# Stored stacks, gate product and maxima buffers in a convolution, attention and experts kernel

## The edit

Three things change. First, `project` stores queries and keys already stacked: [image, half of the heads, q or k, side, 48 rows, 4 x 512], in 12 transfers an image of 256 KB each (the terms that occur twice are stored twice), and `load_stacks` reads them in 8 transfers an image of 48 rows of 8 KB. For that the columns of the query and key weights are put in another order at setup. Second, the gate product has the gate weights, padded with zeros to 32 columns, as its stationary operand and the normed tokens as the moving one; its result is turned by one transpose in the next image, after a copy by ScalarE. The gates' softmax on VectorE moves from pair 0 to pair 1. Third, `mrow` has two buffers, each with its own semaphore.

```diff
 def load_stacks(sp, keep, b, half, q, k, loaded):
-    qk_v = keep.qk_dram.rearrange("b (o t) s (h d) n -> b o t s d h n", o=2, d=DK)
     pairs = slice(half * HEADS // 4, (half + 1) * HEADS // 4)
     for x in range(2):
-        for n, terms in enumerate(QK_TERMS):
-            for o, (part, dst) in enumerate(zip(terms, (q, k))):
-                row = x * SIDE + n * DK
-                sp.dma_start(dst[row:row + DK, pairs, :].bitcast(F32), qk_v[b, o, half, part][:, x::2, :])\
-                    .then_inc(loaded, 16)
+        for o, dst in enumerate((q, k)):
+            sp.dma_start(dst[x * SIDE:x * SIDE + SCORE_ROWS, pairs, :].bitcast(F32),
+                         keep.qk_dram[b, half, o, x].rearrange("r (y n) -> r y n", n=N)).then_inc(loaded, 16)
...
 # prepare_weights, vector: wq and wk (high and low part) and their bias rows
-            for i, dst in enumerate((keep.wq, keep.wk, keep.wv)):
-                nc.vector.tensor_copy(dst[0][:, :, :].rearrange("p k (h d) -> p k h d", h=HEADS), src)
+            for i, dst in enumerate((keep.wq, keep.wk)):
+                for half in range(2):
+                    for x in range(2):
+                        nc.vector.tensor_copy(by_rank(dst[0], half, x), heads_of(qkv_raw[:, :, :], half, x, i))
...
 # project, sync: store(b)
-                sp.dma_start(parts_v[b], parts[:, :, :, :].rearrange("p t s n -> p (t s) n").bitcast(F32))\
-                    .then_inc(s.parts_stored, 16)
+                for i in range(4):
+                    for n, terms in enumerate(QK_TERMS):
+                        sp.dma_start(parts_v[b, i % 2, i // 2, n], parts[:, i, terms[i // 2], :].bitcast(F32))\
+                            .then_inc(s.parts_stored, 16)
...
 # attend, sync: load_max (quad_max and scores take mrow[quad % 2] and mrow_loaded[quad % 2] likewise)
-                                     mrow[i * SQ:i * SQ + SQ // 2, part, :].bitcast(F32)).then_inc(s.mrow_loaded, 16)
+                                     mrow[quad % 2][i * SQ:i * SQ + SQ // 2, part, :].bitcast(F32))\
+                            .then_inc(mrow_loaded[quad % 2], 16)
...
 # attend, vector: quad_max
-                if past(b, 1) or quad > 0:
-                    dve.wait_ge(s.mrow_loaded, ROW_LOADS * unit)
+                if past(b, 1) or quad > 1:
+                    dve.wait_ge(mrow_loaded[quad % 2], ROW_LOADS * (QUADS // 2 * b + quad // 2))
...
 # attend, tensor: back, piece 3
-                    for t in range(NB):
-                        for k in range(KC):
-                            mm = pe.matmul(gate_ps[:, t, :], u2T[:, k, t * P:(t + 1) * P], keep.wgT[:, k, :],
+                    for k in range(KC):
+                        for t in range(NB):
+                            mm = pe.matmul(gateT_ps[t * EC:(t + 1) * EC, :], keep.wgT[:, k, :], u2T[:, k, t * P:(t + 1) * P],
                                            start=(k == 0), stop=(k == KC - 1))
-                    mm.then_inc(s.gate_done, 1)
+                    mm.then_inc(s.gateT_done, 1)
+            def turn_gates(b):
+                pe.wait_ge(s.gateT_ready, b + 1)
+                pe.transpose(gate_bank, gateT[:, :], keep.ident[:, :]).then_inc(s.gate_done, 1)
...
 # attend, tensor: step
+                if j == 0 and past(b, 2):
+                    turn_gates(b - 2)
...
 # attend, scalar: back
+                elif piece == 2:
+                    act.wait_ge(s.gateT_done, b + 1)
+                    nc.scalar.copy(gateT[:, :], gateT_ps).then_inc(s.gateT_ready, 1)
```

More of the change, by code:

```diff
@@ L44 @@
 QK_TERMS = [(0, 0), (1, 0), (0, 1)]
+RANKS = HEADS // 4
 SCORE_ROWS = len(QK_TERMS) * DK
@@ L49 @@
 ROWS = SCORE_ROWS + MAX_PARTS
+EC = P // NB
 def past(b, n):
@@ L179, in _ @@
             pool.memset(keep.pick[:, :, :], 0.0)
+            pool.memset(keep.wgT[:, :, :], 0.0)
             pool.memset(keep.mask[:, :, :, :], MASKED)
@@ L245, in _ @@
             dve.wait_ge(s_ld, LOADED)
-            for i, dst in enumerate((keep.wq, keep.wk, keep.wv)):
-                src = qkv_raw[:, :, :].rearrange("p k (h x) -> p k h x", h=HEADS)[:, :, :, i * DK:(i + 1) * DK]
-                nc.vector.tensor_copy(dst[0][:, :, :].rearrange("p k (h d) -> p k h d", h=HEADS), src)
-                row = qkv_row.rearrange("p (h x) -> p h x", h=HEADS)[:, :, i * DK:(i + 1) * DK]
-                last = nc.vector.tensor_copy(qk_rows[:, i, :].rearrange("p (h d) -> p h d", h=HEADS), row)
@@ L252, in _, with by_rank @@
[L252 to L256, removed]
+            def by_rank(t, half, x):
+                at = half * P + x * SIDE
+                return t[:, :, at:at + SIDE].rearrange("p k (d r) -> p k r d", r=RANKS)
@@ new lines, in heads_of @@
+            def heads_of(t, half, x, i):
+                return t.rearrange("p k (h x) -> p k h x", h=HEADS)[:, :, half * HEADS // 2 + x:(half + 1) * HEADS // 2:2,
+                                                                    i * DK:(i + 1) * DK]
+            for i, dst in enumerate((keep.wq, keep.wk)):
+                for half in range(2):
+                    for x in range(2):
+                        nc.vector.tensor_copy(by_rank(dst[0], half, x), heads_of(qkv_raw[:, :, :], half, x, i))
+                        nc.vector.tensor_copy(by_rank(qk_rows[:, i:i + 1, :], half, x),
+                                              heads_of(qkv_row.unsqueeze(1), half, x, i))
@@ new lines, in _ @@
+            v_raw = qkv_raw[:, :, :].rearrange("p k (h x) -> p k h x", h=HEADS)[:, :, :, 2 * DK:3 * DK]
+            v_row = qkv_row.rearrange("p (h x) -> p h x", h=HEADS)[:, :, 2 * DK:3 * DK]
+            nc.vector.tensor_copy(keep.wv[0][:, :, :].rearrange("p k (h d) -> p k h d", h=HEADS), v_raw)
+            link(nc.vector.tensor_copy(qk_rows[:, 2, :].rearrange("p (h d) -> p h d", h=HEADS), v_row))
+            for i, dst in enumerate((keep.wq, keep.wk)):
+                for half in range(2):
+                    for x in range(2):
+                        nc.vector.tensor_tensor(by_rank(dst[1], half, x), heads_of(qkv_raw[:, :, :], half, x, i),
+                                                by_rank(dst[0], half, x), ALU.subtract)
@@ L257, in _ @@
+            high, low = (part[:, :, :].rearrange("p k (h d) -> p k h d", h=HEADS) for part in keep.wv)
+            nc.vector.tensor_tensor(low, v_raw, high, ALU.subtract)
             dve.wait_ge(s_pe, 1)
@@ L263, in _ @@
                 nc.vector.tensor_copy(keep.g_wT[:, k, :], ps[:, 0, (2 * KC + k) * CI:(2 * KC + k + 1) * CI])
-            nc.vector.tensor_copy(keep.wgT[:, :, :].rearrange("p k e -> p (k e)"), ps[:, 1, 0:KC * E])
+            nc.vector.tensor_copy(keep.wgT[:, :, 0:E], ps[:, 1, 0:KC * E].rearrange("p (k e) -> p k e", e=E))
             nc.vector.tensor_copy(keep.b1T[:, :], ps[:, 2, 0:E * FB])
@@ L294, in project @@
     XS = 3
+    STORED = 16 * 4 * len(QK_TERMS)
     x_loaded = [sems.sem(f"x_loaded{i}") for i in range(XS)]
@@ L337, in project @@
         v_v = keep.v_dram.rearrange("b (t p) n -> b p t n", p=P)
-        parts_v = keep.qk_dram.rearrange("b t s p n -> b p (t s) n")
+        parts_v = keep.qk_dram.rearrange("b h o x (t r) (y n) -> b h o t x (r y) n", t=len(QK_TERMS), n=N)
         def steps(step):
@@ L375, in _ @@
                     store(b)
-            sp.wait_ge(s.parts_stored, 16)
+            sp.wait_ge(s.parts_stored, STORED)
             for half in range(2):
@@ L384, in _ @@
             sp.wait_ge(s.v_stored, 16 * B)
-            sp.wait_ge(s.parts_stored, 16 * B)
+            sp.wait_ge(s.parts_stored, STORED * B)
         @block.tensor
@@ L543, in queries_keys @@
                 if past(b, 1):
-                    act.wait_ge(s.parts_stored, 16 * b)
+                    act.wait_ge(s.parts_stored, STORED * b)
                 for i, bank in enumerate(QK_BANKS):
@@ L754, in attend @@
     v_loaded = [sems.sem(f"v_loaded{i}") for i in range(2)]
-    names = ("minus_ones mx_clear s1_done max_done max_step mrow_ready mrow_loaded s2_done e_done masked pv_done "
+    mrow_loaded = [sems.sem(f"mrow_loaded{i}") for i in range(2)]
+    names = ("gateT_done gateT_ready minus_ones mx_clear s1_done max_done max_step mrow_ready s2_done e_done masked pv_done "
              "oT_ready oq_done o_step o_read x1b_loaded aT_done aT_ready y_done t2_ready t2_step mv2_ready rstd2_step rstd2_ready "
@@ L767, in attend @@
         mxT = m.sb("mxT", [P, SQ])
-        mrow = m.sb("mrow", [P, MAX_PARTS, SQ], F32R)
+        mrow = [m.sb(f"mrow{i}", [P, MAX_PARTS, SQ], F32R) for i in range(2)]
         prob = m.sb("prob", [P, SLOTS, FILLS, N])
@@ L783, in attend @@
         gate = m.sb("gate", [P, NB, E])
+        gateT = m.sb("gateT", [P, P])
         s1_ps = m.psum("s1_ps", [P, 2, 512])
@@ L787, in attend @@
         back_ps = m.psum("back_ps", [P, 2, 512])
-        gate_ps = back_ps[:, 0, 0:NB * E].rearrange("p (t e) -> p t e", e=E)
+        gateT_ps, gate_bank = back_ps[:, 0, 0:P], back_ps[:, 1, 0:P]
+        gate_ps = gate_bank.rearrange("p (t e) -> p t e", e=EC)[:, :, 0:E]
```

(30 more changed lines are left out.)

## What the kernel has to compute

```python
x = conv_nonlocal(x)      # theta, phi, g of 64 channels; softmax(theta phi) g; batch norm; + x
t = to_tokens(x)          # [16, 512, 256]
u = layernorm(t)
qkv = u @ w_qkv + b_qkv   # 16 heads, each [q 16 | k 16 | v 16]
scores = einsum('bhqd,bhkd->bhqk', q, k) * 16 ** -0.5        # causal
t = t + softmax(where(causal, scores, -inf)) @ v @ w_out + b_out
u2 = layernorm(t)
S = softmax(u2 @ Wg.T)                                       # 8 experts
G, I = top_k(S.swapaxes(1, 2), 128)                          # 128 tokens an expert and image
t = t.at[I].add(G * (gelu(u2[I] @ W1 + b1) @ W2 + b2))
out = from_tokens(t)
```

## Where the time went without the edit

| quantity | value |
|---|---|
| time, median of 3 runs | 2279.2 us (2272.34 to 2280.76) |
| the profiled execution's own time | 2270.24 us |
| its span | 2268.2 us |
| busy: PE, DVE, ACT, POOL | 2037.2 (90%), 1295.0 (57%), 990.4 (44%), 718.3 us (32%) |
| bytes moved by DMA | 230.46 MB, 102 GB/s over the span |

### Profiler output for the unedited kernel

The page is one execution under the profiler, slowest core; times in us unless marked ns, Lnnn a source line. Parts: engine busy times, 40 slices in busy tenths (PEclk is TensorE's granted clock), DMA queues, the critical chain, the costliest instruction groups (busy, mean ns, idle before and its releaser), DMA issues. The chain is left out here.

```text
span 2268.2 us, 40383 instructions
## 1 busy us (share of the span) xinstructions
PE 2037.2 (90%) x13479; PEld 1502.5 (66%) x13479; DVE 1295.0 (57%) x2906; ACT 990.4 (44%) x1698; POOL 718.3 (32%) x1058
## 2 busy tenths in 40 slices
PE   6999999778998998989898997199999999999996
PEld 3667666544555555555555554188888988989885
DVE  3666566455666666666666662755555555454543
ACT  1455445314444444444444443155445354454530
POOL 3232223122222222222222222224344443544422
PEclk9999999856778777778878778599999999999997
DMA  2354455756656556566666531313243342433257
GB/s 61 137 170 148 168 181 166 179 123 93 105 98 111 102 95 104 86 102 106 114 98 105 104 62 47 102 22 73 56 82 68 61 89 39 84 66 63 49 126 217
DMA packets 162441, 230.46 MB, mean 102 GB/s; under 512 B 24333, under 2 KB 90390, under 8 KB 162327
## 3 DMA queue, kind: packets, MB, share of 16 engines
q1 hardware_dynamic: 136404, 194.47, 37.5%
q0 software_dynamic: 24576, 33.57, 9.2%
q10 hardware_dynamic: 1348, 0.93, 0.1%
HBM read 127.20 MB, written 100.66 MB: 100 GB/s over the span
## 5 line engine op out<-in xcount | busy, mean ns | idle before, releaser
L1050 ACT ACTIVATE prob<-s_ps 128x512 f32<-128x512 f32 x640 | 370.4, 598 | 465.1 <-PE s_ps L926 460.1
L1068 DVE TENSOR_REDUCE pmax<-s_ps 128x4 f32<-128x512 f32 x640 | 421.6, 685 | 241.8 <-PE s_ps L910 239.3
L1215 POOL TENSOR_SCALAR_AFFINE_SELECT prob<-prob 128x256 f32<-128x256 f32 (+1 forms) x640 | 232.6, 364 | 647.8 <-ACT prob L1050 640.6
L899 PE MATMUL s_ps<-k_stack,q_stack 48*128 48x512 f32 (+3 forms) x1024 | 350.1, 442 | 89.3 <-DVE pmax L1068 69.5
L899 PEld LDWEIGHTS s_ps<-k_stack,q_stack 48*128 48x128 f32 x1024 | 200.2, 240 | 298.4 <-DVE pmax L1068 209.2
L926 PE MATMUL s_ps<-q_stack,k_stack 50*128 50x256 f32 (+3 forms) x1024 | 383.3, 448 | 2.2 <-ACT prob L1050 2.2
L1452 PE MATMUL out_ps<-w_part,h_part 128*128 128x256 f32 x3072 | 366.5, 280 | 10.5 <-DVE out_part L1597 10.5
L1436 PE MATMUL h_ps<-exT_part,w_part 128*128 128x512 f32 x1536 | 362.9, 396 | 9.3 <-DVE exT_part L1552 6.9
L1452 PEld LDWEIGHTS out_ps<-w_part,h_part 128*128 128x128 f32 x3072 | 358.9, 189 | 12.0 <-DVE out_part L1597 11.9
L1396 POOL DMA_INDIRECT acc<-out,rows x128 | 206.0, 1609 | 418.3 <-DVE out L1600 312.4
L1436 PEld LDWEIGHTS h_ps<-exT_part,w_part 128*128 128x128 f32 x1536 | 288.9, 190 | 72.2 <-DVE exT_part L1552 7.6
(11 more groups left out here) (194 smaller groups left out, 2505.4 us busy)
## 6 DMA issues: line engine op xcount, KB each, us to landing
qk_dram<-qk_parts SPq DMA_DIRECT2D x16, 2048.0 KB, 7.3
q_stack<-qk_dram SPq DMA_DIRECT2D x192, 128.0 KB, 9.8
k_stack<-qk_dram SPq DMA_DIRECT2D x192, 128.0 KB, 10.3
v_dram<-v_out SPq DMA_DIRECT2D x16, 1024.0 KB, 5.0
v<-v_dram SPq DMA_DIRECT2D x16, 1024.0 KB, 11.5
w_raw<-in_W SPq DMA_DIRECT2D x16, 1024.0 KB, 5.7
x_in<-in_x SPq DMA_DIRECT2D x16, 512.0 KB, 5.7
acc<-x1b SPq DMA_DIRECT2D x16, 512.0 KB, 2.9
```

Source lines behind the costliest of these rows:

```text
L899: pe.matmul(s1_ps[:, x, col:col + (t + 1) * P], qst[slot][rows, pair, t * P:(t + 1) * P], kst[slot][rows, pair, 0:(t + 1) * P], start=(col ...
L1050: nc.scalar.activation(prob[:, j % SLOTS, f, :], s2_ps[:, (j * FILLS + f) % 2, :], ACT.Exp, scale=DK ** -0.5).then_inc(s.e_done, 1)
L1068: nc.vector.tensor_reduce(pmax[:, j % UNIT, f * NB:(f + 1) * NB], s1_ps[:, (j * FILLS + f) % 2, :].rearrange("p (k n) -> p k n", n=P), AX. ...
L1215: nc.gpsimd.affine_select(out=block, in_=block, compare_op=ALU.is_ge, fill=0.0, base=0, pattern=[[0, len(cols)], [1, P]][2 - len(block.sha ...
```

## A guess before measuring

TensorE was taken to bound projection and attention, the latter at a poor clock. About 28 us of waits and 45 us of clock, less perhaps 4 us drain, 2 or 3 us setup and 6 us transposes, left about 60: 2220 us, range 2165 to 2268.

## Timing with the edit

Run time went up by 29.4%.

| kernel | median | runs | ratio to the kernel before |
|---|---|---|---|
| before | 2279.98 us | 2272.34 to 2281.78 | |
| changed | 2948.88 us | 2947.73 to 2949.78 | 1.2942 (95% interval 1.2912 to 1.2972) |

The account below looks back on a forecast made before the run.

Parts of the forecast that it names:

- 12 stores of 3 MB instead of one of 2 MB are hidden: Projection: 12 stores an image, 3 MB rather than 2 MB, hidden while TensorE-bound, adding perhaps 4 us where the stage drains.
- the 6 or 7 forecast with the setup's copies: Stage before the attention: perhaps 4 us at the drain, plus two or three microseconds of strided copies in the setup.
- the 4 us for the drain: End of the projection stage: the 12 larger stores an image add perhaps 4 us.
- The way to the other side: Projection: stores land late, 15 images wait about 3 us each, clock falls, attention's low stretches move; about 2310 us; slower 0.09.
- The second buffer for maxima would free about 28 us: Attention: of VectorE's 3.6 us wait an image for maxima loads, some half reaches TensorE, about 28 us in all.
- Two low stretches of the clock an image: Attention: set off by the 8-column gate product and the maxima wait; if half goes, about 45 us over 16 images.
- The new gate product would take about the same time as the old: Attention: 128 columns per matmul, about the same time as before, plus one transpose and one small copy.
- TensorE sets the pace in the attention: Attention: TensorE sets the pace, busy nine tenths of the time, at a granted clock of 0.77.
- 8 contiguous loads: Attention: maxima loads queue behind 8 transfers rather than 24 of 128 KB an image; no separate time term.

## Looking back

### Why the prediction was wrong

The forecast was 2220 us; the kernel took 2949 us. The main cause is the shape of the new stores: the destination of each has the two sides as its slowest dimension (the outermost index of its addresses), so that it runs on 2 of the 16 DMA engines, at 51 GB/s instead of up to 380, and ScalarE waits 703 us in all for the buffer to come free. The share of DMA in such a stretch was 13.1%, which is the share of 2 engines. With each store split by side, and nothing else changed, the kernel took 2230 us. The kernel before, with its one store of 128 partitions cut in two, took 2680 us where the first of the two had 122 partitions (2 x 61), and 2292 us where it had 120.

- **The step that failed: that 12 stores of 3 MB instead of one of 2 MB are hidden while TensorE bounds the projection, and cost some 4 us where the stage drains.** I costed the bytes and the number of stores and took the old rate over for them. The rate was the thing that changed: 3 MB took about 60 us, not the 11 us that the old rate gives (2 MB landed in 7.3 us). An image takes TensorE about 25 us, so 60 us cannot be hidden. The stage before the attention grew by 748.7 us. With the stores split by side they are hidden: the projection kept its 25.2 us an image. Even so the stage grew by 18.6 us, against the 6 or 7 forecast with the setup's copies: near the end ScalarE waited once, 8.3 us, for stores, and behind the projection TensorE waited 18.7 us instead of 8.6 us before the attention could start. So the 4 us for the drain were too few by themselves.
- **The way to the other side named the right wait with the wrong size.** The prediction's strongest way to a slower kernel had ScalarE wait about 3 us in each of 15 images for the store to land. It waited in each of 15 images, 46.9 us. Its words "the clock of the projection falls with it" also came true (0.64 to 0.73 instead of 1.00), but its time, 2310 us, left the rate of the stores nearly as it was. It also said that the attention's low stretches of the clock might only move elsewhere; for the one behind the gate product that came true, as told below.
- **The second buffer for maxima would free about 28 us.** The number held: the buffer alone made the attention stage 30.8 us shorter and the kernel 2249.9 us instead of 2274.7. Its make-up held less well. The 28 us were to be wait alone, half of VectorE's 57.3 us, and a low stretch of the clock was to come on top. TensorE's idle time fell by 19 us (79.6 to 60.6), a third of the 57.3 us, and the mean clock of the attention rose from 0.75 to 0.77. The 30.8 us hold both.
- **Two low stretches of the clock an image, half of which would go, for 45 us.** The link between the 8-column gate product and the fall of the clock behind it held: in each of the first 14 images the granted clock was down to 0.50 to 0.60 within 4 us of the old product, and with the 128-column product it was 1.00 in the 8 us behind it. The size did not hold. With that product alone the kernel took 2270.4 us, against 2274.7 us before (ratio 0.9945 to 1.0001), and the mean clock of the attention went from 0.75 to 0.76: the clock fell at other places instead. Buffer and gate product together made the attention 28.5 us shorter, no more than the buffer alone.
- **The new gate product would take about the same time as the old.** It took less, 0.64 us instead of 1.95 us an image, and 9.0 instead of 29.6 us in the attention. But none of it showed by itself: with the new product alone TensorE was busy 21 us less in the attention and idle 21 us more. Its waits for the stacks of queries and keys grew from 7.2 to 26.6 us, and VectorE's wait for the maxima from 57.3 to 90.4 us. So "TensorE sets the pace in the attention" was true only in part: where TensorE came earlier, it found the stacks not yet loaded.
- **The attention stage gained nearly what was forecast, for another reason.** It became 68.3 us shorter. With split stores it became 55.9 us shorter, and about 27 us of these go with the stacked layout and its 8 contiguous loads (862.6 us of attention with the 24 loads as before, 835.2 us with the 8), which the forecast mentioned but gave no term: TensorE waited 26.1 us for stacks with the 24 loads and 4.1 us with the 8. That fits the 20 us saved on the gate product showing only once the loads are faster; a kernel with the 8 loads and the old gate product was not run, so this share is argued and not shown. Why the attention of the changed kernel is another 12 us shorter than with split stores (822.8 against 835.2 us), with the same code in that stage, stays open: TensorE is idle for 66 us in both, and the difference lies in its busy time (754 against 768 us, at a mean clock of 0.79 against 0.78).

The rule behind the main cause stands in the Trainium skill, page "DMA: Bandwidth & Descriptors", section "Why a DMA increments its semaphore by 16 and not by 1": a transfer uses the largest number of engines up to 16 that divides the slowest dimension of both sides. The measured rates for slowest dimensions of 2 and of 122 (51 and 50 GB/s) agree with 2 engines, and the time with 120 (15 engines by the rule) stays within 1% of the old one. An estimate by that rule was open before the run: 2 engines instead of 16 make the 11 us of a store eight times as long, 88 us, far beyond the 25 us of an image. Measured were about 60 us.

### What to carry to other kernels

When a layout in DRAM changes, cost a transfer by the slowest dimension of both its patterns as well as by its bytes, and split it where an outer dimension is short and cannot be merged: two transfers on all engines beat one on two. In a profile the sign is a long wait for a DMA while the DMA share stays at one or two tenths and the rate runs flat. Ask of every forecast that a store is "hidden" by how much its time would have to grow to show. Here a factor of two would have been enough, by an estimate from the changed kernel's trace: of the 70.6 us of an image the store held 64.5 us (issued at 361.7 us, ScalarE free to write at 426.2 us), so about 6 us cannot overlap with it. Of the 25.2 us of an image before, some 19 us were there for the store, and twice 11 us is more.

And time taken off an engine is not yet time taken off the kernel: ask what that engine will wait for when it comes earlier. Here 21 us less work on TensorE turned into 21 us more waiting.

### What the runs showed of the hardware

- A transfer on few engines also holds up the queue that issues it: one store instruction of 256 KB on 2 engines took 4.85 us on SyncE's queue, against 0.37 us for the one store of 2 MB in the kernel before, and 32 us for the store of 122 partitions:

```profile
277.28 32.04 SPq L364 DMA_DIRECT2D qk_dram<-qk_parts  x1
```

- A high DMA share is not yet full rate. The stores split by side, of 64 partitions and 128 KB each, ran at about 200 GB/s while the DMA share was eight to nine tenths, and a store of 120 partitions also at about 200 GB/s, where the one store of 128 partitions reached 360 to 380 GB/s. The DMA view of 60 us in the projection of the kernel before with its store cut into 120 and 8 partitions:

```profile
DMA  0005998999998953100069998999989521000899
GB/s 4 0 0 119 199 199 191 258 205 213 206 242 231 354 199 119 61 0 0 0 154 198 198 216 236 206 212 212 251 229 356 173 110 45 0 0 0 198 197 198
```

  Why is not known; no run tried it. In the steady projection it cost nothing, as both kernels kept 25.2 us an image. Their stage before the attention still grew by 18.6 us (stores split by side) and 13.7 us (cut at 120), near its end.
- TensorE's granted clock fell from 1.00 to 0.5 behind the 16 matmul records of 8 columns of the old gate product, with TensorE counted as busy for 3.9 of 4 us. With 128 columns and the gate weights stationary it did not fall there. Both hold for the first 14 images of the 16. Taking away this low stretch in these images raised the mean clock of the stage by no more than 0.01 (0.75 to 0.76).
